# Second product of the dense experts three steps behind the first, and the split of the recurrent weights moved

**Profile.** One profiled execution on the slowest core, in us unless ns is written; L12 is line 12 of the kernel. 1 busy time (PEld: TensorE's weight loads), 2 busy tenths in 40 slices (PEclk: granted clock), 3 DMA queues, 4 the chain that ended last, 5 costly groups with the idle time before them and its releaser, 6 DMA issues. The chain is left out here.

```text
span 1025.5 us, 22828 instructions
## 1 busy us (share of the span) xinstructions
PE 938.5 (92%) x7535; PEld 788.2 (77%) x7535; DVE 720.4 (70%) x2185; ACT 519.0 (51%) x1497; POOL 469.5 (46%) x659
## 2 busy tenths in 40 slices
PE   2999999999999889797999999999999984499997
PEld 1888888888888778685888989988988972256664
DVE  2789999999998665665566766776766665555453
ACT  1788888888888676653334443333443313111211
POOL 6576776777675557753122212122312222334532
PEclk9999999999999899998999999999999995599999
DMA  9201001000100102216300003400000007311110
GB/s 272 90 19 36 19 19 35 20 19 19 35 3 3 60 33 75 86 52 167 118 1 1 1 4 118 121 1 19 19 2 1 1 1 273 124 36 39 40 36 8
DMA packets 39540, 51.90 MB, mean 51 GB/s; under 512 B 6027, under 2 KB 35488, under 8 KB 39426
## 3 DMA queue, kind: packets, MB, share of 16 engines
q1 hardware_dynamic: 37410, 45.82, 14.3%
q0 software_dynamic: 2016, 4.64, 1.6%
HBM read 46.74 MB, written 4.62 MB: 50 GB/s over the span
## 5 line engine op out<-in xcount | busy, mean ns | idle before, releaser
L622 ACT ACTIVATE cx<-cT,nmax 112x375 f32<-112x375 f32 x256 | 153.3, 601 | 11.1 <-DVE nmax L814 8.9
L806 DVE CUSTOM_DVE_ANT_0 cT<-ps,maskf 112x375 f32<-112x375 f32 x256 | 127.9, 540 | 11.0 <-PE ps L341 10.2
L354 PE MATMUL pt<-ident,cx 112*125 112x112 f32 x768 | 122.7, 283 | 3.3 <-DVE eT L822 1.7
L2020 POOL TENSOR_TENSOR tr<-hT,wihT 128x448 f32<-128x448 f32 x24 | 28.0, 1169 | 212.8 <-ACT wihT L1716 212.8
L354 PEld LDWEIGHTS pt<-ident,cx 112*125 112x125 f32 x768 | 100.7, 188 | 26.5 <-issue 17.4
L1689 ACT ACTIVATE e<-pc,nb,kr 125x112 f32<-125x112 f32 x144 | 62.1, 442 | 53.1 <-DVE nb L1799 53.1
L2214 PE MATMUL e_ph<-e_up,e_xT 128*128 x168 | 80.9, 606 | 1.7 <-DVE e_xT L2437 1.7
L932 DVE SCALAR_TENSOR_TENSOR x_ext<-ps,gates,x_ext 112x256 f32<-112x256 f32 x128 | 53.0, 476 | 40.0 <-PE ps L516 40.0
L1559 PEld LDWEIGHTS pc<-qT,cT 128*125 128x125 f32 x576 | 68.2, 188 | 3.3 <-ACT e L1689 1.2
L1570 PE MATMUL pu<-cx,e 125*112 125x257 f32 x288 | 70.3, 382 | 0.1
L1559 PE MATMUL pc<-qT,cT 128*125 128x112 f32 x576 | 68.5, 272 | 1.3 <-ACT e L1689 1.0
(11 more groups left out here) (348 smaller groups left out, 2723.2 us busy)
## 6 DMA issues: line engine op xcount, KB each, us to landing
e_up<-in_up_dram SPq DMA_DIRECT2D x8, 1024.0 KB, 14.5
ctxT<-in_ctxT_dram SPq DMA_DIRECT2D x16, 375.0 KB, 2.9
cx<-in_ctx_dram SPq DMA_DIRECT2D x48, 125.0 KB
cT<-in_ctxT_dram SPq DMA_DIRECT2D x16, 375.0 KB
rows<-in_ctx_dram SPq DMA_DIRECT2D x12, 375.0 KB
down<-in_down_dram SPq DMA_DIRECT2D x8, 512.0 KB, 7.3
down<-in_w_dram SPq DMA_DIRECT2D x2, 1024.0 KB, 12.7
x_rows<-x_ext SPq DMA_DIRECT2D x4, 455.0 KB, 3.4
```

Source lines behind the costliest of these rows:

```text
L354: m = pe.transpose(pt[:KP, j % 2, kt * S:(kt + 1) * S], ex[:, i % RING, kt * KP:(kt + 1) * KP], ident[:S, :S])
L622: act.activation(ex[:, i % RING, :], sm[:, i % RING, :], ACT.Exp, bias=nmax[par][:, i % H:i % H + 1], accum_out=esum[par][:, h:h + 1]).the ...
L806: dve.tensor_tensor_reduce(sm[:, i % RING, :], ps[:S, j, 0:KEYS], maskf[par][:], 1.0, -3.4028234e38, ALU.mult, ALU.max, mx[par][:, i % H:i ...
```

**Timings so far.**

| what | before |
| --- | --- |
| median of 3 runs | 1027.66 us (1027.02 to 1028.11) |
| the profiled execution: its time, its span | 1027.4 us, 1025.5 us |
| mean granted clock of TensorE | 0.961 |
| TensorE busy over the span | 938.5 us, 92% |
| VectorE, ScalarE, GpSimd busy | 70%, 51%, 46% |
| hid_lo in the stage of the experts | 32 operations, first at 353.8 us, last at 460.5 us |

**Reference program.**

```python
def _L0_ffn_ref(x, w1, b1, w2, b2, centroids, w_route):      # 8 experts of width 128
    ...
    gates = _top_k_softmax(logits, TOP_K)
    h = jax.nn.gelu(jnp.einsum('bsd,edh->bseh', x, w1) + b1, approximate=False)
    expert_out = jnp.einsum('bseh,ehd->bsed', h, w2) + b2
    return jnp.einsum('bse,bsed->bsd', gates, expert_out)

def gru_cell(x, h, wih, whh, bih, bhh):                       # third layer
    gx = x @ wih.T + bih
    gh = h @ whh.T + bhh
    ...

x = x + _L0_xattn_ref(_layernorm(x, axis=-1), ...)
x = x + _L0_ffn_ref(_layernorm(x, axis=-1), ...)
x = x + _L1_xattn_ref(_layernorm(x, axis=-1), ctx_1024, ...)
x = x + _L1_ffn_ref(_layernorm(x, axis=-1), ...)
```

**Modification.** The second product runs three steps behind the first. The split of the recurrent weights `whh` into `wh` high (ScalarE) and low (GpSimd) is done in halves, one half a step, in steps 28 and 29 on ScalarE and 29 and 30 on GpSimd; before, it was whole in steps 20 and 21.

```diff
-    LAG, HIDS, STEPS = 2, 4, NG * E0
+    LAG, HIDS, STEPS = 3, 4, NG * E0
...
-            if n == 20:
-                act.activation(wh[0][:], whh[:], ACT.Copy).then_inc(w_hi, 1)
+            if n in (28, 29):
+                act.activation(wh[0][:, n - 28], whh[:, n - 28], ACT.Copy).then_inc(w_hi, 1)
...
-            if n == 21:
-                pool.wait_ge(w_hi, 6)
-                pool.tensor_tensor(wh[1][:], whh[:], wh[0][:].bitcast(F32), ALU.subtract)
+            if n in (29, 30):
+                pool.wait_ge(w_hi, n - 23)
+                pool.tensor_tensor(wh[1][:, n - 29], whh[:, n - 29], wh[0][:, n - 29].bitcast(F32), ALU.subtract)
```

**Forecast.** The prediction took TensorE to bound the dense experts' stage: 11.9 us of waits plus 2.5 of clock gained (14.4), less 4.9 lost, made 9.5 us off 1027.7, so 1018.2 us, range 1013.8 to 1023.5.

**Effect.** Change in run time: -1.2%.

| | before | after |
| --- | --- | --- |
| median | 1027.34 us (1023.79 to 1028.11, 4 runs) | 1014.10 us (1013.90 to 1014.77, 4 runs) |
| span of the profiled execution | 1025.5 us | 1012.2 us |
| mean granted clock | 0.961 | 0.965 |
| stage of the experts, first matmul to first matmul of the next stage | 118.0 us | 103.9 us |
| the rest of the span | 907.5 us | 908.3 us |

The ratio of the times is 0.9882, 95% interval 0.9866 to 0.9899: the kernel became faster, by 13.2 us as the medians stand. The forecast was 1018.2 us; the time lies 0.3 us above the lower end of its range. The two traced executions, whose rows follow, are 13.3 us apart.

The account below looks back on a forecast made before the run.

Parts of the forecast that it names:

- eight waits for the low part of the hidden rows: Dense experts' stage, second product on TensorE waiting for hid_lo: 11.9 us in all, the longest 5.1, counted as gained.
- the seven short ones: Second product's shorter waits for hid_lo: 6.8 us together, about 1 us each, all to go with 2.63 us more distance.
- The long wait: TensorE's 5.1 us wait after wh_lo on GpSimd in step 21; to go by moving wh_lo and the new slack.
- The step that was mis-sized: the clock: Low clock after the long wait, 0.83 over 420 to 440 us: 3.4 us at worst, 2.5 counted back.
- three jobs on TensorE: Last batch's gate turn, gated bias and first input-weight fold: about 1.2 us new wait each, 3.6 us lost.
- the moved split at the end of the stage: Halves of wh_lo, 1.8 us each, in steps 29 and 30 may delay the last low part: 0.5 us lost.
- ScalarE's exponential: ScalarE's exponential for the gates waits one step longer: 0.8 us lost.
- The way to a slower kernel: Each of three new waits brings the clock down: 13.8 us lost against 11.9 gained, 1029.6 us; slower given 0.04.
- the losses: Costs in the experts' stage: 3.6 us new waits, 0.5 us split halves, 0.8 us exponential; 4.9 us together.

**Why the prediction was right, and 4 us too cautious.**

**What bounds the stage, and what the longer distance does.** The forecast said that TensorE bounds the stage of the dense experts, that it loses 11.9 us there in eight waits for the low part of the hidden rows, and that a second product placed one step (2.63 us) later would lose none of the seven short ones. This held. In the trace after, one wait of 0.3 us is left. The main cause of the 13.2 us is that these waits went, 11.9 us of them in a stage that became 14.1 us shorter, and most of that is the longer distance's doing. The half changes show it: with the longer distance alone the kernel took 1017.1 us, 9.0 us less than the kernel before beside it (1026.0 us), and its stage fell from 118.0 to 107.2 us; with the moved split alone it took 1021.3 us, 4.7 us less. The whole change is 11.9 us below the same 1026.0.

**The long wait.** The forecast gave its 5.1 us to both parts of the change together. Right: with the longer distance alone 2.9 us of waiting stayed there, 1.9 us of it for another product of GpSimd, the low part of the next group's inputs, that stood behind the whole split; with the split moved, even at the old distance, nothing stayed. The two parts overlap in this wait and in the clock behind it, so their gains do not add up: 10.8 and 7.8 us in the stage for 14.1 us of both, 9.0 and 4.7 us in the medians for 11.9. In the stage 1.7 us of the 7.8 are chance besides: a fall of the clock behind one of the short waits that stayed away in that trace.

**The step that was mis-sized: the clock.** The forecast put 2.5 us for the clock. It looked at one fall only, that behind the 5.08 us wait, and capped it at 3.4 us from a 20 us window that also held the idle time. In the starts of the matmuls that fall costs 2.1 us, and a second one, behind a wait of 1.9 us at 384 us, 1.7 us: 3.8 us in all. The seven shorter waits had been taken as about 1 us each; they went from 0.2 to 1.9 us, and it is the longest of them that had a fall behind it. That the idle time caused the longer fall was shown by filling it: 24 matmuls whose results nobody reads, put into the wait of the kernel before, kept the clock at its full level and made the stage 1.9 us shorter, though TensorE had more to do. That is one trace against one; over seven and ten executions the kernel was 1.7 us faster (ratio 0.9984, interval 0.9971 to 0.9998).

**The waits themselves were read too short.** The forecast took them from the rows of the matmuls, 11.9 us. The weight loads of the same product waited 17.0 us in 15 waits, of which 1.3 us are left. Some 2 us of the gain are in neither of the other terms. The starts of the matmuls show 1.5 us of them: six second products of the kernel before started 0.05 us behind the end of their low part without a wait being told, none did after, and the products with no wait told ran 2.9 us beyond their usual length before and 1.4 us after. The rest is in tenths.

**The new waits.** The forecast saw three jobs on TensorE that would now wait for a VectorE add one step later, at 1.2 us each, 3.6 us. They are there, with 1.17, 0.79 and 0.96 us, 2.9 us. It added 0.5 us for the moved split at the end of the stage and 0.8 us for ScalarE's exponential. At the end stands a wait of 0.44 us. Its row names VectorE's add, but the last low part ended at the same moment (448.36 us). With the longer distance alone that low part was done 0.7 us before the second product started, and the wait was the same 0.44 us; so it belongs to the distance, which the forecast didn't charge here, and the moved split used up slack and cost nothing. The exponential did wait 1.8 us for the choice of the gates, but that lay beneath the wait for the gates and cost nothing of its own. Moving the three jobs one step later showed it: their waits went, 0.87 us came back through the late exponential and gelu, 1.47 us as a wait for GpSimd's low part, and the stage was only 0.4 us shorter. So the loss was 3.4 us where 4.9 had been counted.

**The way to a slower kernel** was that each of the three new waits would bring the clock down. None did in the trace: the clock was 1.00 from 352 to 452 us, through waits of 1.17, 0.96 and 0.79 us.

**The sum.** Waits: 11.9 us gone, 3.7 us left or new (0.3 among them for the low part). Clock: 3.8 us. Waiting that no row tells, and tenths beside it: 2.1 us. That is 14.1 us in the stage. The forecast's three errors, 1.3 us too little for the clock, 2.1 us of waiting not seen and 1.5 us too much for the losses, all point the same way and make 4.9 us; 0.3 us of waiting that stayed and the 0.8 us of the rest take the difference down to 4 us. The rest of the program was 0.8 us longer in the traced execution, and between 906.0 and 908.3 us in all six traces, so two microseconds of any comparison here may not be the change. The time lies 0.3 us inside the forecast's range, less than that; the mechanism was right, but that the number fell inside is luck.

**What to carry to other kernels.**

Where the bounding engine waits for a short chain on other engines, one more step of distance can take all the short waits at once, as here, if the buffers are there already; but the operations behind the moved one slide with it, so look at which jobs that stay in their places now come too early and make the bounding engine wait. Price a wait of TensorE by the starts of the matmuls around it, not by its idle time alone: the clock may be at half for a while behind it, and short waits may not be told at all. And before moving the jobs that now cause waits, see what stands just beneath them; here most of the new waiting came back in another place.

**What the runs showed of the hardware.**

Behind a wait of 1.9 us TensorE's clock fell to half in two traces (0.54 and 0.52 in the 3.5 us from 384.5 us on) and not in two others: with the split alone moved, the same wait of 1.89 us at the same place left it at 1.00, and so did one of 1.92 us, followed by one of 0.98, with the longer distance alone. At the start of the stage a wait of 1.90 us left it at 1.00 too, in the kernel with the filled wait, and so did every wait of 1.61 us and less in the stage. The Trainium skill, in "TensorE: Matmul & The Clock Gate", section "What's actually happening", says that a hardware block sets the clock to 1.2 or 2.4 GHz by how busy the engine has been recently, and in the same part that the number of slow matmuls of one kernel differs from run to run. The traces agree in both: half and full are the two levels seen, and the same wait did and did not bring a fall.
